# Order of mask and context copy, split of the wait of the scores, and gelu in two halves, in a fused attention and recurrence kernel

## The chip, the core and the metric

One core of one Trainium2 chip. Times are device microseconds of one launch. [...] Each engine runs its own instructions in order and waits on semaphores; the order of every queue is written out by hand in this kernel.

## What is computed

Input x is 64 batches of 64 positions with 256 features, and a condition of 64 x 256. Four layers are added to x one after the other; the change touches the first alone, a transformer layer with self-attention (16 heads of 16, causal), attention on 4 tokens made from the condition, a gate between the two, and a feed-forward with gelu:

```python
scores = einsum('bhqd,bhkd->bhqk', q_is, k_is) * scale + causal
is_ctx = einsum('bhqk,bhkd->bhqd', softmax(scores), v_is) ... @ Wo_is + bo_is
cs_scores = einsum('bhqd,bhkd->bhqk', q_cs, k_cs) * scale
cs_ctx = einsum('bhqk,bhkd->bhqd', softmax(cs_scores), v_cs) ... @ Wo_cs + bo_cs
gate = sigmoid(concatenate([is_ctx, cs_ctx], -1) @ Wgate + bgate)
x = ln(z + gate * cs_ctx + (1 - gate) * is_ctx)
x = ln(x + gelu(x @ W1 + b1, approximate=False) @ W2 + b2)
return x @ Wout + bout
```

Layers two and three are a recurrence and an LSTM over the 64 positions, layer four is a linear state recurrence behind a convolution.

## The kernel before

The first layer works on 32 units. A unit is a pair of batches (128 rows); four units make a chunk, eight chunks all. `slots` calls a function `slot(c, p)` for chunk c and pair p on every engine: chunks 0, 1 and 7 and the drain behind them are written out, chunks 2 to 6 are a hardware loop. A slot is a software pipeline: in it, unit u = 4c + p gets its attention, unit u-1 is projected and gated (`projected`), unit u-2 goes up through the feed-forward (`fed`), u-3 comes down (`summed`), and u-4 is closed (`closed`).

TensorE's slot, in order: `scores(c, p)`, down-projection (`ff_down`, L1349), turn of x1 (`turn_x1`, L1302), `project` (L1293 to L1297), `out_proj` (L1360), `transposes` (L1250 and L1254), work for the next chunk (`fold_values` L1186, `key_tile` L1196, `query_tile` L1203, `value_tile` L1215), `pv` (probabilities by values, L1269), up-projection (`ff_up`, L1340), turn of x2 (`turn_x2`, L1302 as well). In slots 1 to 3 of the last chunk `ff_up` stands ahead of `pv`; in the first slots of chunk 0 there is nothing to feed yet.

`scores` writes the main scores of 16 heads (L1235) over PSUM banks 0 and 1 and the cross scores (L1242) into bank 2, which also takes the context (`ctx_ps`, by `pv`) and the transposed cross-probabilities. The main scores are added onto a causal mask that ScalarE writes into banks 0 and 1 beforehand (`seed_mask`, L1704, semaphore `seeded_done`). The transposed probabilities (`pT_ps`) lie in banks 0 and 1 too, so the mask of the next unit waits for both copies of them: `pt0_done` (VectorE, `copy_pT`, L1543) and `pt1_done` (ScalarE, L1687). `scores` waits for the mask, for the copies of the cross-probabilities (`cspt_done`, L1693) and for the copy of the context (`ctx_done`, `copy_context`, L1699). Its last matmul raises `scores_ps`, which the maxima of VectorE (L1514) wait for. `apart` is a step of its own on an engine's queue that counts up a semaphore nobody waits for.

ScalarE's slot, in order: `exps` (L1679, L1681), copies of x1 (L1723), `gate` (a tanh, L1716), `copies` (L1687, L1693), copies for the next chunk (`fold_copy` L1711, `key_tile` L1666), `copy_context`, `seed_mask` of the next unit, `gelu` (eight instructions, L1741, into `hT`, semaphore `gelu_done`), copies of x2 (L1731). In slots 1 to 3 of the last chunk `copy_context` stands behind gelu. The table of functions is changed by ACT_TABLE_LOAD ahead of gelu (L1741) and of the exponential (L1679). The down-projection of a unit waits for its first four gelus, then in its middle for the other four.

Of the kernel before, what the change touches and what calls it, by code (L numbers as in the profile page):

```python
# [29 lines left out]
PAIRS = CB // 2  # L30
UNITS = NCH * PAIRS
FF = 4 * D
FT = FF // P
# [7 lines left out]
def cond_resid_kernel(nc, a, out):  # L41

    ctx = ExitStack()
    with ctx:
        def sem(name):
            return ctx.enter_context(nc.semaphore(name))
# [88 lines left out]
        def col(name, k):  # L135
            c = COL[name] + k
            return cols[:, c:c + 1]
# [75 lines left out]
        cspt_done = sem("cspt_done")  # L213
        ctx_done = sem("ctx_done")
# [25 lines left out]
        def count(value):  # L240

            return max(value, 0) if isinstance(value, int) else value

        def apart(eng):


            eng.sem_inc(passed, 1)
# [72 lines left out]
        u = carve(4, CN)  # L320
# [789 lines left out]
        def _(pe):  # L1110
# [108 lines left out]
            def scores(c, p):  # L1219
                u = PAIRS * c + p  # L1220
                if p == 0:
                    pe.wait_ge(qt_done, KT * (c + 1))
                    pe.wait_ge(ld_kbd, 16 * HG * (c + 1))
                    pe.wait_ge(kcsbd_done, KT * (c + 1))

                pe.wait_ge(seeded_done, u + 1)
                pe.wait_ge(cspt_done, 2 * u)
                pe.wait_ge(ctx_done, u)
                apart(pe)
                for g in range(KT):  # L1230
                    for r in range(2):
                        rows = slice(64 * r, 64 * r + 64)
                        for half in range(2):
                            b = 2 * p + half
                            mm(s_ps[half * 64:half * 64 + 64, r, g * 256:(g + 1) * 256],  # L1235
                               qT[rows, g, b * T:(b + 1) * T],
                               k_bd[rows, g, :, b * T:(b + 1) * T], start=False, stop=g == 1,
                               skip_group_check=True)
                for g in range(KT):
                    for half in range(2):  # L1240
                        b = 2 * p + half
                        x = mm(cs_ps[half * 64:half * 64 + 64, g * 32:(g + 1) * 32], qT[:, g, b * T:(b + 1) * T],  # L1242
                               kcs_bd[:, g, :, b * NK:(b + 1) * NK], start=True, stop=True)
                x.then_inc(scores_ps, 1)
# [413 lines left out]
        @block.scalar  # L1658
        def _(act):
            ac = act.activation  # L1660

            def key_tile(n, g):
                if g == 0:
                    act.wait_ge(ld_kbd, 16 * HG * n)
                act.wait_ge(kq_ps, 4 * n + g + 1)
                ac(kT[:, g, :], psum[:, 4 + g, :], ACT.Identity, bias=col("bk_is", g)).then_inc(kt_done, 1)  # L1666

            def values(n):
                act.wait_ge(pv_ps, count(PAIRS * n - 2))
                act.wait_ge(v_ps, 2 * n + 1)  # L1670
                for half in range(2):
                    for h2 in range(2):
                        dst, src = values_of(0, half, h2)
                        ac(dst, src, ACT.Copy).then_inc(v0_done, 1)

            def exps(c, p):
                u = PAIRS * c + p + 1
                act.wait_ge(sub_done, u)
                ac(e, e, ACT.Exp, scale=SCALE).then_inc(exp_done, 1)  # L1679
                act.wait_ge(cssub_done, u)  # L1680
                ac(cs_e, cs_e, ACT.Exp, scale=SCALE).then_inc(csexp_done, 1)  # L1681

            def copies(c, p):
                u = PAIRS * c + p
                act.wait_ge(pt_ps, u + 1)
                act.wait_ge(pv_ps, u)
                ac(pT[:, 4:8, :], pT_ps[:, 4:8, :], ACT.Copy).then_inc(pt1_done, 1)  # L1687
                if first_slot(c, p, 0):
                    act.wait_ge(zero_done, 2)
                act.wait_ge(a_ps, u)  # L1690
                for half in range(2):
                    d = slice(half * 64, half * 64 + 64)
                    ac(cs_pT[d, d], cspT_ps[:, d], ACT.Copy).then_inc(cspt_done, 1)  # L1693

            def copy_context(c, p):
                u = PAIRS * c + p
                act.wait_ge(pv_ps, u + 1)
                act.wait_ge(a_ps, u)
                ac(ctxT, ctx_ps, ACT.Copy).then_inc(ctx_done, 1)  # L1699

            def seed_mask(u):
                act.wait_ge(pt0_done, u)
                act.wait_ge(pt1_done, u)
                ac(s_ps.rearrange("p a (h k) -> p (a h) k", k=T), mask_f.unsqueeze(1).broadcast_to([P, H, T]), ACT.Copy  # L1704
                   ).then_inc(seeded_done, 1)

            def fold_copy(c):
                act.wait_ge(vw_ps, c + 1)
                act.wait_ge(st_vw, 64 * c)
                for r in range(2 if since(c, 1) else 0, 4):  # L1710
                    ac(vw_stage[:, r, :], psum[:, 4 + r, :], ACT.Copy).then_inc(vw_done[r // 2], 1)  # L1711

            def gate(q, i):
                act.wait_ge(abias_done, PAIRS * q + i + 1)
                g = proj3[:, 2 * D:3 * D]
                ac(g, g, ACT.Tanh, scale=0.5).then_inc(th_done, 1)  # L1716

            def copy_x1(q, i):
                u = PAIRS * q + i
                act.wait_ge(x1t_ps, u + 1)  # L1720
                act.wait_ge(ff_ps, 2 * u)
                for k in range(KT):
                    ac(x1T[:, k, :], x1_places(u)[k], ACT.Identity, bias=col("ln1_b", k),  # L1723
                       scale=col("ln1_g", k)).then_inc(x1t_done, 1)

            def copy_x2(q, i):
                u = PAIRS * q + i
                act.wait_ge(x2t_ps, u + 1)
                act.wait_ge(wout_ps, u)
                for k in range(1 if x1_last(u) else KT):  # L1730
                    ac(x2T[:, k, :], x2_places(u)[k], ACT.Identity, bias=col("ln2_b", k),  # L1731
                       scale=col("ln2_g", k)).then_inc(x2t_done, 1)

            def gelu(q, i):
                u = PAIRS * q + i
                act.wait_ge(c_ps, u)
                for f in range(FT):
                    if f % 4 == 0:
                        act.wait_ge(ff_ps, 2 * u + f // 4 + 1)
                    c0 = COL["b1"] + f  # L1740
                    ac(hT[:, f, :], psum[:, 6 + f // 4, f % 4 * P:(f % 4 + 1) * P], ACT.Gelu,  # L1741
                       bias=cols[:, c0:c0 + 1]).then_inc(gelu_done, 1)

            def slot(c, p):
                projected, fed, summed = (back(c, p, lag) for lag in (1, 2, 3))
                last = not before(c, NCH - 1)
                if first_slot(c, p, 0):
                    fold_copy(0)
                if opens(c):
                    exps(c, p)  # L1750
                if first_slot(c, p, 0):
                    values(0)
                if fed:
                    copy_x1(*fed)
                if projected:
                    gate(*projected)
                if opens(c):
                    copies(c, p)
                    if p == 1 and not last:
                        fold_copy(c + 1)  # L1760
                    if p == 2 and not last:
                        key_tile(c + 1, 0)
                    if not last or p == 0:
                        copy_context(c, p)
                    if p < 3 or not last:
                        seed_mask(PAIRS * c + p + 1)
                if fed:
                    gelu(*fed)
                if opens(c) and last and p > 0:
                    copy_context(c, p)  # L1770
                if summed:
                    copy_x2(*summed)
                if opens(c):
                    if p == 2 and not last:
                        key_tile(c + 1, 1)
                    if p == 3 and not last:
                        values(c + 1)

            act.wait_ge(half_done, 2)
            act.wait_ge(ld_first, LD_FIRST)  # L1780
            for g in range(KT):
                key_tile(0, g)
            act.wait_ge(ld_cond, LD_COND)
            seed_mask(0)
            slots(act, slot)
            act_tail(act)

# [126 lines left out]
```

## Time and profile before

| | before |
|---|---|
| median of three runs | 963.5 us (961.48 to 964.22) |
| profiled execution | 963.51 us |
| its span, first to last instruction | 961.7 us |
| mean granted clock of TensorE | 0.992 |
| busy: PE, PEld | 925.2 us (96%), 793.0 us (82%) |
| busy: DVE, ACT, POOL | 548.0 us (57%), 517.3 us (54%), 214.4 us (22%) |
| chain that ended last, by engine | PE 76%, DVE 9%, ACT 5%, issue 4% |

Times on the timeline run from the start of the span. The transformer layer's slots run from 23 to about 600 us, the recurrences from there to about 920, the last layer's end behind them. PEld is the loading of weights, which overlaps the matmuls. A float32 matmul of the kernel is recorded as two. The idle time in brackets is that of the engine ahead of the row, and behind the arrow stands what ended it.

### The profile page before, as it was taken

What the parts mean: (1) busy time and instruction counts of PE and PEld (TensorE: products, weight loads), DVE (VectorE), ACT (ScalarE), POOL (GpSimd) and SP (SyncE); (2) the same over time, 40 slices, a digit from 0 to 9 for tenths busy, and PEclk for the clock granted to TensorE, in tenths of its full rate; (3) what the DMA queues carried; (4) which work ended last, traced back from release to release, by engine and by line L of the source; (5) the groups of instructions that cost most, each with busy time, mean ns of one, the idle gap of its engine ahead of it and who ended that gap; (6) DMA issues with size and microseconds to landing.
All of it is one profiled execution on the core that took longest, in us unless ns stands there. A gap on an engine that the chain in (4) does not pass through costs nothing.

```text
span 961.7 us, 33848 instructions
## 1 busy us (share of the span) xinstructions
PE 925.2 (96%) x13620; PEld 793.0 (82%) x13620; DVE 548.0 (57%) x1326; ACT 517.3 (54%) x1238; POOL 214.4 (22%) x333
## 2 busy tenths in 40 slices
PE   9789999999999999999999999999999999999896
PEld 5557788878888878878878878999999999999555
DVE  3664766856766766766766754234434433443456
ACT  1354675665765756657666553444444444444373
POOL 2031222222322222232231222211111111111242
PEclk9899999999999999999999999999999999999999
DMA  9621222221321322122221013112212100000005
GB/s 303 186 68 22 67 67 45 78 66 36 104 47 45 85 44 85 46 44 87 51 56 47 1 43 110 31 43 46 46 37 48 35 15 15 14 14 20 11 2 175
DMA packets 73309, 57.37 MB, mean 60 GB/s; under 512 B 42656, under 2 KB 57888, under 8 KB 73248
## 3 DMA queue, kind: packets, MB, share of 16 engines
q1 hardware_dynamic: 73248, 56.52, 22.4%
q8 instruction: 43, 0.70, 0.3%
q14 instruction: 18, 0.15, 0.0%
HBM read 35.39 MB, written 12.71 MB: 50 GB/s over the span
## 4 chain that ended last, share of the span: by engine, by line
PE 76%; DVE 9%; ACT 5%; issue 4%; POOL 0%; DVEq 0%; ACTq 0%; POOLq 0%
PE psum L474 30%; PE psum L1340 11%; PE psum L1349 8%; PE psum L1235 3%; PE psum L1203 3%; PE psum L1215 2%; PE psum L1196 2%; PE psum L1250 2%; PE psum L1360 2%; PE psum L1293 2%; PE psum L1296 2%; PE psum L1269 2%; DVE arena L1534 1%; DVE arena L1528 1%; PE psum L1302 1%
## 5 line engine op out<-in xcount | busy, mean ns | idle before, releaser
L474 PEld LDWEIGHTS psum<-arena 128*64 128x64 f32 x7728 | 289.9, 137 | 1.9 <-DVE arena L687 1.5
L474 PE MATMUL psum<-arena 128*64 128x64 f32 (+1 forms) x7728 | 290.9, 238 | 0.1
L1340 PE MATMUL psum<-arena 128*128 128x128 f32 x1024 | 124.2, 280 | 3.6 <-DVE arena L1573 2.0
L1340 PEld LDWEIGHTS psum<-arena 128*128 128x128 f32 x1024 | 118.4, 194 | 6.7 <-issue 2.2
L1349 PE MATMUL psum<-arena 128*128 128x256 f32 x512 | 119.5, 387 | 1.0 <-ACT arena L1741 1.0
L1349 PEld LDWEIGHTS psum<-arena 128*128 128x128 f32 x512 | 95.2, 191 | 14.1 <-ACT arena L1741 1.2
L1514 DVE TENSOR_REDUCE arena<-psum 128x16 f32<-128x1024 f32 x32 | 39.2, 1224 | 104.5 <-PE psum L1242 104.4
L1820 POOL TENSOR_TENSOR arena<-arena 128x256 f32<-128x256 f32 x32 | 23.4, 732 | 281.1 <-DVE arena L1551 281.1
L810 ACT ACTIVATE arena<-psum 128x256 f32<-128x256 f32 x64 | 24.7, 385 | 100.3 <-PE psum L474 100.3
L1741 ACT ACTIVATE arena<-psum,arena 128x128 f32<-128x128 f32 x256 | 71.5, 373 | 5.1 <-PE psum L1340 4.7
L667 DVE TENSOR_TENSOR arena<-arena 128x128 f32<-128x128 f32 x64 | 18.9, 296 | 86.6 <-ACT arena L810 86.6
L1716 ACT ACTIVATE arena<-arena 128x256 f32<-128x256 f32 x32 | 13.3, 417 | 95.3 <-DVE arena L1551 95.3
L1528 DVE TENSOR_REDUCE arena<-arena 128x16 f32<-128x1024 f32 x32 | 39.0, 1220 | 34.7 <-ACT arena L1679 34.7
L1679 ACT ACTIVATE arena<-arena 128x1024 f32<-128x1024 f32 x32 | 33.9, 1058 | 42.9 <-DVE arena L1521 42.9
L1837 POOL TENSOR_TENSOR arena<-arena 128x1 f32<-128x1 f32 x64 | 38.3, 599 | 80.1 <-DVE arena L1584 80.1
L929 POOL COPY arena<-arena 128x256 f32 (+1 forms) x32 | 21.9, 687 | 139.2 <-DVE arena L680 135.9
L935 POOL COPY arena<-arena 128x128 f32 (+1 forms) x64 | 27.1, 423 | 114.6 <-DVE arena L695 114.6
L827 ACT ACTIVATE psum<-arena 128x512 f32<-128x512 f32 (+1 forms) x96 | 45.0, 510 | 0.1
L1235 PE MATMUL psum<-arena 64*64 64x256 f32 x512 | 36.5, 402 | 6.7 <-ACT arena L1699 3.6
L1741 ACT ACT_TABLE_LOAD x30 | 38.5, 1283 | 4.8 <-PE psum L1340 4.3
L1534 DVE TENSOR_TENSOR arena<-arena 128x1024 f32<-128x1024 f32 x32 | 39.2, 1225 | 1.1
L1521 DVE TENSOR_TENSOR arena<-psum,arena 128x1024 f32<-128x1024 f32 x32 | 38.9, 1215 | 0.0
(160 smaller groups left out, 1548.1 us busy)
## 6 DMA issues: line engine op xcount, KB each, us to landing
arena<-in_xT SPq DMA_DIRECT2D x16, 512.0 KB, 4.2
vw_dram<-arena SPq DMA_DIRECT2D x32, 256.0 KB, 3.7
arena<-vw_dram SPq DMA_DIRECT2D x64, 128.0 KB, 2.7
arena<-arena SPq DMA_DIRECT2D x64, 64.0 KB, 2.4
arena<-in_x_nat SPq DMA_DIRECT2D x8, 512.0 KB, 4.0
arena<-arena SPq DMA_DIRECT2D x128, 32.0 KB, 2.9
arena<-taps_dram SPq DMA_DIRECT2D x16, 256.0 KB, 3.5
out<-arena SPq DMA_DIRECT2D x16, 256.0 KB, 3.1
```

Source lines behind the costliest of these rows:

```text
L474: x = mm(psum[COLS * c:COLS * c + COLS, bank, at:at + n], w[:, COLS * c:COLS * c + COLS], src, start=False, stop=stop, skip_group_check=True)
L827: return ac(psum[:, bank, 0:n * P].rearrange("p (g b) -> p g b", b=P), rows.unsqueeze(2).broadcast_to([P, n, P]), ACT.Copy)
L1235: mm(s_ps[half * 64:half * 64 + 64, r, g * 256:(g + 1) * 256], qT[rows, g, b * T:(b + 1) * T], k_bd[rows, g, :, b * T:(b + 1) * T], start= ...
L1340: x = mm(psum[:, 6 + half, j * P:(j + 1) * P], w1[:, k, f * P:(f + 1) * P], x1T[:, k, :], start=k == 0, stop=k == 1)
L1349: x = mm(psum[:, 6, 0:D], hT[:, k, :], w2[:, k, :], start=k == 0, stop=k == FT - 1)
L1514: dve.tensor_reduce(nmax, s3, AX.X, ALU.max).then_inc(nmax_done, 1)
L1521: tt(e3, s3, nmax.unsqueeze(2).broadcast_to([P, H, T]), ALU.subtract).then_inc(sub_done, 1)
L1528: dve.tensor_reduce(rsum, e3, AX.X, ALU.add).then_inc(rsum_done, 1)
L1534: tt(e3, e3, rinv.unsqueeze(2).broadcast_to([P, H, T]), ALU.mult).then_inc(p_done, 1)
L1679: ac(e, e, ACT.Exp, scale=SCALE).then_inc(exp_done, 1)
L1741: ac(hT[:, f, :], psum[:, 6 + f // 4, f % 4 * P:(f % 4 + 1) * P], ACT.Gelu, bias=cols[:, c0:c0 + 1]).then_inc(gelu_done, 1)
L1837: tt(rstd[:, w:w + 1], ve[:, w:w + 1], neg_half, ALU.pow).then_inc(scaled, 1)
```

## The change

In `scores`, the waits for `cspt_done` and `ctx_done` move from the front to the place between the main and the cross scores, with an `apart` of their own. On ScalarE, `seed_mask` of the next unit comes ahead of `copy_context`. `gelu` takes a half as an argument, and in slots 1 to 3 of the last chunk `copy_context` stands between its halves; elsewhere the halves follow each other.

```diff
--- before.py
+++ after.py
@@ -1224,8 +1224,6 @@
                     pe.wait_ge(kcsbd_done, KT * (c + 1))
 
                 pe.wait_ge(seeded_done, u + 1)
-                pe.wait_ge(cspt_done, 2 * u)
-                pe.wait_ge(ctx_done, u)
                 apart(pe)
                 for g in range(KT):
                     for r in range(2):
@@ -1236,6 +1234,9 @@
                                qT[rows, g, b * T:(b + 1) * T],
                                k_bd[rows, g, :, b * T:(b + 1) * T], start=False, stop=g == 1,
                                skip_group_check=True)
+                pe.wait_ge(cspt_done, 2 * u)
+                pe.wait_ge(ctx_done, u)
+                apart(pe)
                 for g in range(KT):
                     for half in range(2):
                         b = 2 * p + half
@@ -1731,10 +1732,10 @@
                     ac(x2T[:, k, :], x2_places(u)[k], ACT.Identity, bias=col("ln2_b", k),
                        scale=col("ln2_g", k)).then_inc(x2t_done, 1)
 
-            def gelu(q, i):
+            def gelu(q, i, half):
                 u = PAIRS * q + i
                 act.wait_ge(c_ps, u)
-                for f in range(FT):
+                for f in range(4 * half, 4 * half + 4):
                     if f % 4 == 0:
                         act.wait_ge(ff_ps, 2 * u + f // 4 + 1)
                     c0 = COL["b1"] + f
@@ -1760,14 +1761,16 @@
                         fold_copy(c + 1)
                     if p == 2 and not last:
                         key_tile(c + 1, 0)
+                    if p < 3 or not last:
+                        seed_mask(PAIRS * c + p + 1)
                     if not last or p == 0:
                         copy_context(c, p)
-                    if p < 3 or not last:
-                        seed_mask(PAIRS * c + p + 1)
                 if fed:
-                    gelu(*fed)
+                    gelu(*fed, 0)
                 if opens(c) and last and p > 0:
                     copy_context(c, p)
+                if fed:
+                    gelu(*fed, 1)
                 if summed:
                     copy_x2(*summed)
                 if opens(c):
```

## Rows read from the trace of the kernel before

**Rows 1.** Waits of PE: who waited for whom, us in total, times, longest.

```profile
PE psum L1235 <- ACT arena L1699: 3.6, 2, 1.8
PE psum L1235 <- ACT psum L1704: 3.2, 2, 1.7
```

**Rows 2.** Groups by line, PE, 80 to 520 us: busy, mean ns | idle before.

```profile
L1235 PE MATMUL psum<-arena 64*64 64x256 f32 x400 | 27.4, 389 | 0.0
```

**Rows 3.** Timeline of a looped slot: start, us, engine, line, operation, count.

```profile
258.89 0.39 ACT L1699 ACTIVATE arena<-psum 128x256 f32<-128x256 f32 x1
...
259.16 1.05 ACT L1704 ACTIVATE psum<-arena 128x1024 f32<-128x1024 f32 x1
...
262.40 0.38 PE L1302 MATMUL psum<-arena 128*128 128x128 f32 x2
...
262.71 1.09 PE L1235 MATMUL psum<-arena 64*64 64x256 f32 x16
...
263.74 0.43 PE L1242 MATMUL psum<-arena 128*64 128x32 f32 x8
```

**Rows 4.** Timeline of the last chunk, slot 1 into slot 2 (unit 30).

```profile
534.64 1.03 ACT L1704 ACTIVATE psum<-arena 128x1024 f32<-128x1024 f32 x1 [0.38 <-DVE arena L1543]
...
536.98 2.18 ACT L1741 ACTIVATE arena<-psum,arena 128x128 f32<-128x128 f32 x8
...
537.47 0.44 PE L1302 MATMUL psum<-arena 128*128 128x128 f32 x2
...
539.00 0.43 ACT L1699 ACTIVATE arena<-psum 128x256 f32<-128x256 f32 x1
...
539.69 1.09 PE L1235 MATMUL psum<-arena 64*64 64x256 f32 x16 [1.78 <-ACT arena L1699]
...
541.19 1.22 DVE L1514 TENSOR_REDUCE arena<-psum 128x16 f32<-128x1024 f32 x1 [3.62 <-PE psum L1242]
...
543.71 1.06 ACT L1679 ACTIVATE arena<-arena 128x1024 f32<-128x1024 f32 x1 [2.27 <-DVE arena L1521]
...
544.63 0.38 PE L1302 MATMUL psum<-arena 128*128 128x128 f32 x2
```

**Rows 5.** Timeline of the last chunk, slot 3 (unit 31).

```profile
555.87 1.67 PE L1235 MATMUL psum<-arena 64*64 64x256 f32 x16 [1.78 <-ACT arena L1699]
...
562.38 0.38 PE L1302 MATMUL psum<-arena 128*128 128x128 f32 x2
```

**Rows 6.** Windows: length, busy PE, PEld, DVE, ACT, POOL, PEclk, DMA share, GB/s.

```profile
37.00:38.00 1.00, 0.75 (x8) 0.62 (x12) 0.00 (x0) 0.11 (x1) 0.00 (x0) 0.50 0.75 225
557.00:558.00 1.00, 1.00 (x16) 0.51 (x8) 0.00 (x0) 0.61 (x1) 0.00 (x0) 0.50 0.00 0
```

**Rows 7.** Timeline of chunk 0, slot 0 into slot 1 (unit 1).

```profile
33.97 0.44 ACT L1693 ACTIVATE arena<-psum 64x64 f32<-64x64 f32 x2
...
34.67 1.08 PE L1269 MATMUL psum<-arena 128*32 128x64 f32 x32 [1.23 <-ACT arena L1693]
...
37.25 1.99 PE L1235 MATMUL psum<-arena 64*64 64x256 f32 x16 [1.50 <-ACT psum L1704]
...
39.86 1.23 DVE L1514 TENSOR_REDUCE arena<-psum 128x16 f32<-128x1024 f32 x1 [4.00 <-PE psum L1242]
```

**Rows 8.** Timeline of chunk 0, VectorE ahead of the maxima of unit 2.

```profile
53.30 0.41 DVE L1588 TENSOR_SCALAR arena<-arena 128x256 f32<-128x256 f32 x1 [0.67 <-POOL arena L1837]
```

**Rows 9.** Timeline of a looped slot, the transposes on PE.

```profile
255.44 1.04 PE L1250 MATMUL psum<-arena 128*128 128x128 f32 x8
256.31 0.27 PE L1254 MATMUL psum<-arena 128*64 128x128 f32 x1
```

**Rows 10.** The page's costliest groups: busy, mean ns | idle before.

```profile
L1741 ACT ACT_TABLE_LOAD x30 | 38.5, 1283 | 4.8 <-PE psum L1340 4.3
```

**Rows 11.** Timeline of ScalarE in the drain.

```profile
579.15 0.42 ACT L1716 ACTIVATE arena<-arena 128x256 f32<-128x256 f32 x1 [2.78 <-DVE arena L1551]
580.90 1.14 ACT L1741 ACTIVATE arena<-psum,arena 128x128 f32<-128x128 f32 x4 [1.33 <-PE psum L1340]
```

## The prediction

> **What bounds the kernel now.** I read the page's busy shares first (they stand in the table of the section on the profile): TensorE is busy nearly throughout, the other engines for little more than half of the span. An edit can therefore pay only where TensorE stands still, so the next view is the waits of TensorE. Two kinds of waits stand in front of the score matmuls (line 1235): two times 1.8 us for the copy of the context (L1699), 3.6 us together, and two times some 1.6 us for the mask (L1704), 3.2 us together [rows 1]. That is all that the edited order can be blamed for. Where these four lie is asked next. Between 80 and 520 us, 25 score groups, the same line has an idle time of 0.0 us [rows 2]. So the looped middle has nothing to gain, and the timeline of one of its slots says why: context copy and mask are written at 258.89 and 259.16, the scores that need them start at 262.71, directly behind the turn of x2 (L1302), because the up-projection of the feed-forward lies between [rows 3]. The four waits lie in the two ends of the run: slots 0 to 2 of chunk 0, and slots 2 and 3 of the last chunk.
>
> **The change part by part.** The sum is made against the profiled execution, 963.51 us (span 961.7 and 1.8 around it), which is also the median of the three runs, 963.5.
>
> *Last chunk, gelu cut in two.* Here the up-projection stands ahead of the product with the values, so only two transposes separate that product from the next scores. Before unit 30 TensorE's turn of x2 starts at 537.47; the scores start at 539.69, after the eight gelus (536.98) and the context copy (539.00, 0.43 us) [rows 4]. In the looped slot the same two steps follow each other by 0.31 us (262.40 to 262.71) [rows 3]. The mask is no obstacle: it was written at 534.64, 1.03 us long [rows 4]. After the change the main scores wait for that mask alone and can start near 537.85: 1.8 us earlier, the idle time that the row gives as 1.78.
>
> What is late next? The cross scores need the copy. The gelus start every 0.25 us (eight from 536.98 to 539.00), so with four ahead of it the copy moves from 539.00 to about 538.00 and ends at 538.43. From a copy's end to the first matmul behind it TensorE took 0.26 us (539.43 to 539.69) [rows 4], so cross scores could start at 538.7; they are due 1.03 us behind the main ones (262.71 to 263.74 [rows 3]), at 538.88. The wait is covered by 0.2 us; if that cover went, each further tenth would cost a tenth. The second half of gelu ends 0.3 us later than now, near 539.5; the down-projection begins behind the cross scores, near 539.3, with the first half, and needs the second one only in its middle. VectorE had waited 3.62 us for the cross scores and the exponential 2.27 us for VectorE [rows 4]: both cover a shift of 1.8. So 1.8 us is won before unit 30, and the same before unit 31, where the idle time is again 1.78 [rows 5]. Sum so far 3.6.
>
> *The clock behind the second wait.* At unit 30 scores to the end of the down-projection took 539.69 to 544.63, 4.94 us [rows 4]; at unit 31 it took 555.87 to 562.38, 6.51 us [rows 5]. The difference, 1.57 us, is the clock: the granted clock stands at 0.50, the 1.2 GHz level, from 557 to 558 [rows 6], and it fell just after the idle time of 1.78. If that idle time goes, I take the fall to go with it: 1.57 us. The ends are 0 (the clock falls anyway) and 1.57.
>
> *Unit 1, the mask ahead of the copy.* The product with the values of unit 0 runs from 34.67 to 35.75; then copy and mask follow one another on ScalarE and the scores start at 37.25, after 1.50 us of waiting for the mask [rows 7]. ScalarE is free at 34.41 (33.97 and 0.44), while that product runs. Written first, the mask (1.03 us [rows 4]) ends at 35.44, before the product does, and the scores start near 35.80: 1.45 us earlier. The copy still follows the product and lands near 36.2 (35.75 and 0.43), long before the cross scores want it, near 37. VectorE had waited 4.00 us for these scores [rows 7], so the chain of softmax moves with them. The clock makes this uncertain: it is at 0.50 here as well [rows 6], and these scores took 1.99 us, against 1.09 in the loop [rows 3, 7]. If the clock comes back earlier too, 0.90 more is won (2.35); if the earlier work only runs slow for longer, 0.90 is given back (0.55). I take 1.45, as the scores start while the clock is down in either case.
>
> *Unit 2.* The mask no longer follows the copy, so it moves up by 0.27 us, the step between the two (258.89 to 259.16 [rows 3]). But VectorE normalises until 53.71 (53.30 and 0.41) and then goes straight on to the maxima [rows 8], so an earlier score hits a busy engine. I take 0; the ends are 0 and 0.27. Unit 3 is behind a key tile and gains nothing.
>
> *The loop.* Mask and copy change places on ScalarE with their total unchanged; the mask's own condition (both transposed copies) is a condition of the value product too, so it never waits longer than the copy did. On TensorE the wait for copy and cross-probabilities, with a semaphore step of its own, now stands between the main and the cross scores, 31 times; one step more per slot than before. The nearest row is the group of transposes, which is cut in the same way by a wait and a step ahead of its last one: eight transposes take 1.04 us from 255.44, the ninth follows at 256.31, with no idle time [rows 9]. So I cost it at 0. The dear end is what a wait costs TensorE when it must start anew, 0.26 us (539.43 to 539.69 [rows 4]): 8.1 us over 31 units. I go with the cheap end because in the loop the signals are old: the copy is done at 259.28, 3.4 us ahead of the scores at 262.71 [rows 3].
>
> *A reload of the tables.* Putting a copy between gelus could force a table load, 1.283 us each [rows 10]. Against it stands that the gelu at 580.90, the next work of ScalarE behind a tanh at 579.15, waits for TensorE alone and starts with no load ahead of it [rows 11]; so other functions do pass between gelus. I take 0; the dear end is a rival below.
>
> Sum: 1.8 + 1.8 + 1.57 + 1.45 = 6.6 us. 963.5 - 6.6 = **956.9 us**. Everything behind (the recurrent part and the tail) waits for the last of these units, and moves along.
>
> **The rivals.** *The clock falls as before, or somewhere else.* Only the 1.57 goes, 958.5. For it: two idle times of the same 1.78 us had a fall after one and none after the other [rows 4, 5], so idle time alone doesn't decide it. Against it: with the two idle times gone, nothing in that stretch looks like a pause. The Trainium skill, page TensorE: Matmul & The Clock Gate, section What's actually happening, says that the place at which the clock changes shifts from run to run with the phase at the kernel's start. By that rule not every run of the kernel before need hold this fall, and the median would gain 5.0 rather than 6.6; one profiled run can't show it.
>
> *A table load between the halves.* One load of 1.283 us in the slots before units 30 and 31 pushes the exponential behind it, whose idle time of 2.27 has 0.47 left once the scores come 1.8 earlier: 0.8 shows twice, 958.5. Against it is the gelu without a load [rows 11]. The Trainium skill, page ScalarE: Activation LUTs, section Rules for kernel authors, asks that all work of one table set be done before the next, and gives about 2.7 us for every switch; by that figure 2.2 would show twice and the time would be 961.4. The trace's own load is 1.283.
>
> *The wait shows in part.* If the step between the two kinds of scores costs 0.1 us, 31 of them take back 3.1: 960.0. For it: each slot changes the tile there from 64x64 to 128x64 [rows 3], which the transposes don't do in theirs as sharply (128x128 to 128x64). Against it: those transposes, without idle time [rows 9].
>
> *The wait moves instead of going.* The cross scores wait for the copy as the scores did, VectorE starts hardly earlier, and of the 3.6 us in the last chunk a third is left, of unit 1's 1.45 half: 1.9 us, 961.6. Against it stands the cover of 0.2 us there and of nearly 1 us in unit 1.
>
> *Slower.* The wait costs its full price in the loop, where today nothing waits: 0.26 us in each of 31 units, 8.1 against 6.6, so 965.0. It decides from 0.21 us per unit on (6.6 by 31). Only a restart after idle time has shown such a price, so TensorE would have to stand still at each of these waits.
>
> **How the numbers follow.** Forecast as summed 0.51; clock 0.18; table load 0.03; wait in part 0.13; wait moves 0.10; slower 0.05. About 0.3%, 2.9 us, is what a measurement of this kernel can tell from no change, so faster means below 960.6. The first four cases lie there: 0.85. The fifth and most of the last lie within: 0.13; slower by more than that, 0.02. The range reaches down to 955.0 (an earlier clock at unit 1, 0.90, unit 2's 0.27, and what the other ends leave) and up to 961.0, the wait in part at 960.0 with some of unit 1's 0.90 given back: the first four cases, less their edges.
>
> **What would show it.** Right: in the waits of TensorE the two lines of L1699 and L1704 in front of the scores are gone; scores of units 30 and 31 start within 0.4 us of the turn of x2; the clock stays at 1.00 from 556 on; scores of unit 1 start by 36; the looped slots keep their lengths. Wrong: idle time in front of the cross scores (then the copy is late); slots of the loop longer by a tenth or more each (then the wait has a price); a table load between the gelus.

## The result, and the profile after

The changed kernel takes 955.22 us (median of five runs, 951.93 to 957.81) against 963.5 us (961.48 to 964.22). Runs of both on the same chip give a ratio of 0.9907, with a 95% interval of 0.9888 to 0.9925: 9.0 us less, between 7.2 and 10.8. The forecast was 6.6 us less, with 955.0 as the lower end of its range; 0.9907 of 963.5 is 954.5. The direction and most steps came as forecast, the gain was larger.

The profiled execution took 951.93 us, the fastest of the five, with a span of 950.1. The page's busy shares of the kernel after (in the rows PE is TensorE, PEld its loading of weights, DVE VectorE, ACT ScalarE, POOL GpSimd and SP SyncE):

```profile
span 950.1 us, 33865 instructions
PE 919.2 (97%) x13620; PEld 788.6 (83%) x13620; DVE 547.8 (58%) x1326; ACT 518.5 (55%) x1238; POOL 214.0 (23%) x333
```

TensorE does the same 13620 matmuls and is busy 6 us less for them (925.2 before). The mean granted clock of the profiled execution is 0.999, where it was 0.992; I put these 6 us down to the clock, so only the rest of the 11.6 us between the two spans can come from waits that went.

Waits of TensorE in the kernel after, whole run (who waited for whom, us in total, times, longest):

```profile
PE psum L1341 <- DVE arena L1574: 2.0, 1, 2.0
...
PE psum L1233 <- ACT psum L1705: 1.4, 1, 1.4
...
PE psum L1303 <- DVE arena L1589: 1.0, 2, 0.7
```

The diff shifts the lines by one or two: the main scores are now L1233, the cross scores L1243, the context's copy L1700, the mask L1705, the gelu L1742. Of the four waits of [rows 1] one is left, the mask of unit 2 (1.38 us, 1.66 before); so the prediction's sign that both lines in front of the scores would be gone came only in part. No line of the cross scores stands among the waits: the wait that the change added ends nowhere last.

Timeline of the last chunk, into unit 30, after (start, us, engine, line, operation; it answers to [rows 4]):

```profile
528.06 1.03 ACT L1705 ACTIVATE psum<-arena 128x1024 f32<-128x1024 f32 x1 [0.37 <-DVE arena L1544]
...
530.40 1.14 ACT L1742 ACTIVATE arena<-psum,arena 128x128 f32<-128x128 f32 x4
...
530.89 0.44 PE L1303 MATMUL psum<-arena 128*128 128x128 f32 x2
...
531.26 1.09 PE L1233 MATMUL psum<-arena 64*64 64x256 f32 x16
...
531.41 0.40 ACT L1700 ACTIVATE arena<-psum 128x256 f32<-128x256 f32 x1
...
531.68 1.17 ACT L1742 ACTIVATE arena<-psum,arena 128x128 f32<-128x128 f32 x4
...
532.28 0.42 PE L1243 MATMUL psum<-arena 128*64 128x32 f32 x8
...
535.28 1.06 ACT L1680 ACTIVATE arena<-arena 128x1024 f32<-128x1024 f32 x1 [0.43 <-DVE arena L1522]
```

The main scores follow the turn of x2 by 0.37 us, where they followed it by 2.22. The copy comes 1.01 us behind the first gelu (forecast 1.02), stands between two groups of four with no table load, and ends at 531.81; the cross scores start 1.02 us behind the main ones with no idle time. The exponential still waits 0.43 us for VectorE (forecast 0.47): the cover held.

Groups by line in the middle of the run, after, PE from 100 to 515 us, 24 units, 20 of them in the hardware loop (busy, mean ns | idle before; the first answers to [rows 2]):

```profile
L1233 PE MATMUL psum<-arena 64*64 64x256 f32 x384 | 26.3, 389 | 0.0
...
L1243 PE MATMUL psum<-arena 128*64 128x32 f32 x192 | 10.2, 228 | 0.0
```

To see where the time went I take from each trace the distance between the starts of the scores of following units (the start of their first weight load). In us:

| stretch | before | after | less |
|---|---|---|---|
| start to unit 0 (loads) | 23.41 | 22.72 | 0.69 |
| unit 0 to 1 | 13.82 | 12.04 | 1.78 |
| 1 to 2 | 14.75 | 12.91 | 1.84 |
| 2 to 3 | 15.08 | 15.36 | -0.28 |
| 3 to 4 | 23.02 | 21.41 | 1.61 |
| 4 to 5 | 18.03 | 17.10 | 0.93 |
| 5 to 29 (24 units, 20 in the loop) | 415.40 | 415.39 | 0.01 |
| 29 to 30 | 16.16 | 14.33 | 1.83 |
| 30 to 31 | 16.18 | 14.34 | 1.84 |
| 31 to the recurrent part | 46.71 | 45.38 | 1.33 |
| from there to the end | 359.16 | 359.16 | 0.00 |

Five of these rows are in the forecast (units 1, 2, 30, 31 and the stretch behind 31). Those for units 4 and 5 are not. The first row is not the change's: in the ten profiled kernels of this document unit 0 starts between 22.21 and 23.58 us, under either order.

### The profile page after: what moved, and what is told of

Its sections match the earlier page's. It is cut to its first block, busy times and chain, and to the rows that moved or that the text cites. A ratio compares the mean times of both kernels' runs of the same rounds, so it can differ in the third digit from the quotient of the medians.

```text
span 950.1 us, 33865 instructions
## 1 busy us (share of the span) xinstructions
PE 919.2 (97%) x13620; PEld 788.6 (83%) x13620; DVE 547.8 (58%) x1326; ACT 518.5 (55%) x1238; POOL 214.0 (23%) x333
## 4 chain that ended last, share of the span: by engine, by line
PE 78%; DVE 9%; issue 4%; ACT 4%; POOL 0%; DVEq 0%; ACTq 0%; POOLq 0%
PE psum L474 31%; PE psum L1341 11%; PE psum L1350 8%; PE psum L1233 3%; PE psum L1203 3%; PE psum L1215 2%; PE psum L1196 2%; PE psum L1251 2%; PE psum L1361 2%; PE psum L1294 2%; PE psum L1297 2%; PE psum L1270 2%; PE psum L1303 1%; DVE arena L1535 1%; DVE arena L1529 1%
## 5 line engine op out<-in xcount | busy, mean ns | idle before, releaser
L1341 PE MATMUL psum<-arena 128*128 128x128 f32 x1024 | 122.6, 278 | 3.9 <-DVE arena L1574 2.0
L1341 PEld LDWEIGHTS psum<-arena 128*128 128x128 f32 x1024 | 116.7, 192 | 7.1 <-ACT arena L1724 2.3
L1350 PEld LDWEIGHTS psum<-arena 128*128 128x128 f32 x512 | 94.7, 190 | 13.5 <-ACT arena L1742 0.7
L1742 ACT ACTIVATE arena<-psum,arena 128x128 f32<-128x128 f32 x256 | 71.8, 372 | 13.9 <-PE psum L1341 13.6
L667 DVE TENSOR_TENSOR arena<-arena 128x128 f32<-128x128 f32 x64 | 18.9, 296 | 86.6 <-ACT arena L810 86.6
L669 DVE TENSOR_TENSOR arena<-arena 128x128 f32<-128x128 f32 x64 | 18.8, 294 | 33.5 <-ACT arena L812 33.5
```

The costliest lines, as they stand in the source:

```text
L1341: x = mm(psum[:, 6 + half, j * P:(j + 1) * P], w1[:, k, f * P:(f + 1) * P], x1T[:, k, :], start=k == 0, stop=k == 1)
L1350: x = mm(psum[:, 6, 0:D], hT[:, k, :], w2[:, k, :], start=k == 0, stop=k == FT - 1)
```

## The experiments

Eight kernels: each of the three edits alone, two of them without the third (two pairings), both orders with TensorE's pauses filled, and one that goes further. The third pairing, mask and cut without the split wait, was not run.

**Both orders with the pauses filled.** The clock is in dispute: is the gain beyond the order (units 2 and 4, the stretch behind 31) the clock? The first kernel keeps the old order and puts spare identity matmuls into TensorE's pauses around units 1, 2, 30 and 31; their results are used by nothing.

```
def fill(bank, at, n):
    for _ in range(n):
        mm(psum[:, bank, at:at + P], ident, ident, start=True, stop=True, skip_group_check=True)
...
if isinstance(u, int) and u in (1, 2):
    fill(3, 256, 6)
if isinstance(u, int) and u in (30, 31):
    pe.wait_ge(abias_done, u - 1)
    fill(5, 0, 7)
...
if first_slot(c, p, 0) or first_slot(c, p, 1):
    fill(3, 256, 5)
```

The first two groups stand ahead of the scores, the last one ahead of the transposes; more stand behind the transposes of slot 0 and ahead of the up-projection of units 0 and 1.

> The kernel before, with its order unchanged, and spare matmuls (identity by identity, into bank columns that nobody reads) put into the pauses of TensorE in chunk 0 and ahead of the scores of units 1, 2, 30 and 31. Theory A (the clock: pauses of TensorE let its clock fall, at 34, 78 and 556 us in the profile of before, and the falls cost some 6 us there): the pauses stay, the falls go, 956 to 958 us, mean granted clock 0.998 or more, little spread. Rival B (the gain of chunk 0 beyond 1.45 us comes from the order of work, not from the clock): spare matmuls bring nothing, 963 to 964 us.

Measured: 960.3 us, ratio 0.9960 (0.9945 to 0.9974), so 3.9 us less with the order of before and more work. That lies between the two expectations: the clock is part of it, but not 6 us. In its profiled execution the recurrent part starts 4.9 us sooner than before (597.66 for 602.55 us), and 2.4 us are lost behind that, in part by a fall of the clock at 911 us; so filling some pauses does not keep a fall from another place. Windows of three kernels around unit 1's scores, which start at 37.25, 36.83 and 34.79 us (length, busy PE, PEld, DVE, ACT, POOL, PEclk, DMA share, GB/s); first the kernel before:

```profile
34.00:36.00 2.00, 1.08 (x32) 0.87 (x32) 1.76 (x5) 0.58 (x4) 0.00 (x0) 0.50 0.01 3
36.00:38.00 2.00, 0.75 (x8) 0.62 (x12) 0.00 (x0) 1.11 (x2) 0.00 (x0) 0.50 0.72 196
```

the old order with filled pauses:

```profile
36.00:38.00 2.00, 2.00 (x29) 1.42 (x28) 0.00 (x0) 0.69 (x1) 0.00 (x0) 1.00 0.69 194
```

and the kernel after:

```profile
34.00:36.00 2.00, 1.85 (x54) 1.26 (x56) 1.11 (x3) 1.03 (x2) 0.00 (x0) 1.00 0.19 64
```

In these windows the granted clock is 0.50, its lower level of 1.2 GHz, in the kernel where TensorE pauses, and 1.00, its upper level of 2.4 GHz, in the two where the pause is filled or gone.

The same filling for the kernel after (the early pauses only, as the late ones are gone there):

> The changed kernel with the same spare matmuls in the pauses that are left to it in chunk 0 (none in the last chunk, which has no pause left). Theory A: all runs come to where the fastest of the changed kernel is, 950.5 to 952.5 us, clock 0.998 or more, and the difference to the filled kernel of before is the removed waiting alone, 5.1 us (1.8 + 1.8 + 1.45). Rival B: 955 us as without them, and a difference to the filled kernel of before of 8 us.

Measured: 956.14 us, ratio 0.9923 (0.9908 to 0.9938): nothing more is won, and theory A's 950.5 to 952.5 did not come, though the mean granted clock of its six runs is 0.9973 (0.9966 in the five of the change). Against the filled kernel before, the two traces differ by the order, and by the fillings ahead of units 1, 30 and 31, which only the old order has: unit 0 to 1 takes 12.04 instead of 13.39 (1.35 less), 1 to 2 takes 13.02 instead of 13.19, 2 to 3 15.25 instead of 15.08, 4 to 5 17.11 instead of 18.03, and units 30 and 31 1.82 less each. The ratios of these two differ by 3.6 us, with some 2 us of uncertainty, their timelines by 5.9 in these rows. That is at the edge of what the ratios allow, so they confirm the direction and not the size.

**One edit alone.** The wait alone:

```
-                pe.wait_ge(cspt_done, 2 * u)
-                pe.wait_ge(ctx_done, u)
                 apart(pe)
...
+                pe.wait_ge(cspt_done, 2 * u)
+                pe.wait_ge(ctx_done, u)
+                apart(pe)
```

> The kernel before with the split of the waits of the scores alone: mask still behind the context copy, gelu uncut. In the last chunk the main scores start 1.8 us earlier, but the cross scores wait for the copy behind the whole of gelu (ends at 539.43), so VectorE starts about 1.0 us earlier before units 30 and 31; unit 1 wins nothing as its mask is late. Both theories: 2.1 us by order. A: the fall at 556 gets rarer, so 960 to 961.5. B: 961.4.

Measured: 960.1 us, ratio 0.9963 (0.9949 to 0.9976). Waits of TensorE, 500 to 580 us, with the wait alone (L1243 is the cross scores):

```profile
PE psum L1243 <- issue: 1.2, 2, 0.6
```

and its timeline at unit 30:

```profile
537.85 2.17 ACT L1742 ACTIVATE arena<-psum,arena 128x128 f32<-128x128 f32 x8
539.86 0.43 ACT L1700 ACTIVATE arena<-psum 128x256 f32<-128x256 f32 x1
...
540.40 0.42 PE L1243 MATMUL psum<-arena 128*64 128x32 f32 x8 [0.59 <-issue]
```

The copy stands behind all eight gelus, and the cross scores start 0.11 us after it ends: the wait has moved onto them, with 0.6 us left of 1.8. The stretches from unit 29 to the recurrent part win 2.4 of the 3.7 us of order that the whole change wins there. The 24 units of the middle take 415.39, so the split wait has no price that shows in the loop.

The cut of gelu alone:

```
-            def gelu(q, i):
+            def gelu(q, i, half):
...
-                    gelu(*fed)
+                    gelu(*fed, 0)
                 if opens(c) and last and p > 0:
                     copy_context(c, p)
+                if fed:
+                    gelu(*fed, 1)
```

> The kernel before with gelu cut in two alone: all scores still wait for the context copy. It ends 1.0 us earlier in slots 1 and 2 of the last chunk (538.43 instead of 539.43), so units 30 and 31 start 1.0 us earlier each, with 0.8 us of pause left. Both theories: 2.0 us by order. A: the fall at 556 gets rarer, so 960 to 961.5. B: 961.5.

Measured: 960.69 us, ratio 0.9971 (0.9957 to 0.9986). Waits of TensorE, 500 to 580 us, with gelu's cut alone:

```profile
PE psum L1235 <- ACT arena L1699: 1.5, 2, 0.7
```

1.5 us are left of the 3.6 of [rows 1]; the slots before units 30 and 31 take 15.12 and 15.15, together 2.1 less. Each of the two edits takes more than half of the same idle time; only both together take it all.

The mask's move alone:

```
-                    if not last or p == 0:
-                        copy_context(c, p)
                     if p < 3 or not last:
                         seed_mask(PAIRS * c + p + 1)
+                    if not last or p == 0:
+                        copy_context(c, p)
```

> The kernel before with the mask ahead of the context copy alone; all scores wait for the copy, gelu is uncut. Theory A (order and clock): unit 1 waits for the copy that follows the mask, so it wins 0.4 to 0.8 us; unit 5 starts 0.9 us earlier against unit 4, since ScalarE, held by the copy until the value product was done, came late to gelu and to the exponential of unit 4; the last chunk stays at 16.2 us between units 29 and 30. By order 1.5 us, so 961.5 to 962. Rival C (unit 5's gain belongs to the split of the wait): unit 5 stays at 18.0 us behind unit 4.

Measured: 960.71 us, ratio 0.9969 (0.9954 to 0.9984). Unit 5 follows unit 4 after 17.11 us (18.03 before), though the wait is not split and gelu is not cut, so rival C is out. Without the split wait, unit 1's scores still wait 0.70 us, now for the copy, and the fall of the clock stays:

```profile
36.60 1.98 PE L1235 MATMUL psum<-arena 64*64 64x256 f32 x16 [0.70 <-ACT arena L1699]
```

Three windows of this kernel around its unit 30 (length, busy PE, PEclk, DMA share, GB/s):

```profile
536.00:538.00 2.00, 0.97 (x35) 1.00 0.00 0
538.00:540.00 2.00, 1.25 (x16) 0.87 0.04 8
540.00:542.00 2.00, 2.00 (x14) 0.50 0.00 0
```

Its two late pauses are nearly those of before (1.78 and 1.61 us, before 1.78 twice), but the clock falls after the first of them; in the kernel before it fell after the second [rows 5, 6]. The Trainium skill, page TensorE: Matmul & The Clock Gate, section What's actually happening, says that the clock's change shifts with the phase at which the kernel starts. This trace agrees: no order is edited between those two units, unit 30's scores start only 0.94 us earlier than before (538.75 for 539.69), and the fall, worth 1.3 us, changed its place.

**The change without one edit.** Without gelu's cut (wait and mask kept):

```
...
-                    gelu(*fed, 0)
+                    gelu(*fed)
                 if opens(c) and last and p > 0:
                     copy_context(c, p)
-                if fed:
-                    gelu(*fed, 1)
```

> The changed kernel without the cut of gelu: the context copy stands behind all of gelu in the last chunk. Theory A: units 1 and 5 as in the changed kernel (12.0 us behind unit 0, 17.1 us behind unit 4), the last chunk as with the wait split alone, 2.4 of 3.7 us won. By order 1.35 + 0.9 + 2.4 = 4.7 us, and the clock of chunk 0 holds more often than before: 956 to 958. Rival C: unit 5 won by the cut of gelu, then it stays at 18.0.

Measured: 955.78 us, ratio 0.9918 (0.9896 to 0.9939). Its trace lacks 1.3 us of the change's gain, 0.65 behind each of units 30 and 31, as with the wait alone; the ratio lies 1.1 us above the change's, inside an uncertainty of some 2.7.

Without the mask's move (wait and cut kept):

```
-                    if p < 3 or not last:
-                        seed_mask(PAIRS * c + p + 1)
                     if not last or p == 0:
                         copy_context(c, p)
+                    if p < 3 or not last:
+                        seed_mask(PAIRS * c + p + 1)
```

> The changed kernel without the mask's move: wait split and gelu cut. Theory A: units 30 and 31 start 14.3 us behind the unit ahead, as in the changed kernel, 3.7 us by order; chunk 0 as before with its pause of 1.5 us ahead of unit 1 and its falls of the clock, unit 5 at 18.0 us: 959 to 960, mean clock 0.994. Rival C: unit 5 at 17.1 us.

Measured: 958.09 us, ratio 0.9951 (0.9933 to 0.9969). So by the ratios the last chunk's part is worth 4.7 us (forecast 5.2) and the mask's move, on top of it, 4.2 (forecast 1.45), with some 2.5 us of uncertainty. This is where the forecast falls short. Timeline of this kernel at unit 1:

```profile
34.50 0.65 PE L1270 MATMUL psum<-arena 128*32 128x64 f32 x32 [1.23 <-ACT arena L1694]
36.66 1.80 PE L1233 MATMUL psum<-arena 64*64 64x256 f32 x16 [1.50 <-ACT psum L1705]
```

and the windows (columns as above):

```profile
34.00:36.00 2.00, 0.65 (x32) 0.52 (x32) 1.59 (x5) 1.01 (x4) 0.00 (x0) 1.00 0.07 14
36.00:38.00 2.00, 1.34 (x16) 0.86 (x16) 0.00 (x0) 0.52 (x1) 0.00 (x0) 0.73 0.65 198
38.00:40.00 2.00, 2.00 (x20) 1.55 (x14) 0.93 (x1) 0.00 (x0) 0.00 (x0) 0.50 0.65 191
```

Here the product of unit 0 still ran at the full clock (0.65 us), the pause of 1.50 us for the mask followed, and then the clock fell.

**One edit more.** In chunk 0 the up-projection is issued early, ahead of the transposes, to fill; in its slot 3 it waits for an addition of VectorE (L1574), 2.0 us, the longest wait left above. This kernel is the change, with the up-projection of that slot behind the value product, as in the loop:

```
-                filling = isinstance(c, int) and c == 0
+                filling = isinstance(c, int) and c == 0 and p < 3
```

> The changed kernel, and in slot 3 of chunk 0 the up-projection stands behind the value product, as it does in the loop, instead of ahead of the transposes, where it waited 1.96 us for VectorE. The transposes can start at 71.9 us of the changed kernel's trace, and query tiles follow; unit 4 starts 1.7 us earlier (19.7 instead of 21.4 us behind unit 3). One pause fewer for the clock to fall in. Theory A: 1.7 us under the changed kernel, 952.5 to 954. Rival D (the pause only moves, to the wait for the probabilities or to unit 5): as the changed kernel, 955.

Measured: 950.2 us (949.16 to 951.47), ratio 0.9858 (0.9837 to 0.9878): faster than both kernels. Its TensorE in slot 3 (timeline; the up-projection is L1341):

```profile
71.37 1.09 PE L1251 MATMUL psum<-arena 128*128 128x128 f32 x8 [0.25 <-DVE arena L1535]
...
72.66 3.70 PE L1203 MATMUL psum<-arena 128*128 128x512 f32 x8
...
76.88 3.84 PE L1341 MATMUL psum<-arena 128*128 128x128 f32 x32
...
82.59 1.09 PE L1233 MATMUL psum<-arena 64*64 64x256 f32 x16
```

and the same up-projection in the change:

```profile
73.59 3.81 PE L1341 MATMUL psum<-arena 128*128 128x128 f32 x32 [1.96 <-DVE arena L1574]
```

The wait is gone; unit 3 to 4 takes 20.08 instead of 21.41, and 4 to 5 takes 16.01 instead of 17.10, together 2.4 us. The ratios differ by 4.7, with some 2.7 us of uncertainty, so the timeline's 2.4 lies inside it, and whether more was won isn't shown. The two profiled spans, 949.7 and 950.1, can't tell: from the recurrent part to the end this profile takes 361.59 us where the change has 359.16, in part because the clock fell there (window of this kernel, columns as above):

```profile
902.00:903.00 1.00, 1.00 (x7) 1.00 (x6) 0.27 (x1) 0.00 (x0) 1.00 (x1) 0.50 0.00 0
```

The profiles of the filled kernel before and of the wait alone have a fall in that tail as well, those of before and after do not; so this edit is not needed for it.

## Why the forecast was right in direction and too small

**Right: the last chunk.** 1.8 and 1.8 were forecast, 1.83 and 1.84 came. Copy, cover and exponential stand where the sum put them. One of the two edits alone gave 2.1 or 2.4 of the 3.7.

**Right: the costs put at nothing.** The 24 units of the middle take 415.40 and 415.39 us, so the wait between the kinds of scores costs 0.00 us per unit, and the rivals "in part" (0.1 per unit) and "slower" (0.26) fall. That is as the argument from the age of the signals had it. A table load between the halves did not come: the page of after still counts 30 loads at the gelu's line. That the wait would move onto the cross scores did come true where gelu wasn't cut, with 0.6 us each, and not in the change.

**Right: units 1 and 2 by order.** Unit 1 was put at 1.45, the filled kernels give 1.35. In the kernel after, the mask is written ahead of the copy and ends at 34.64, as the product of unit 0 ends, and the scores follow that product without a wait:

```profile
33.63 1.01 ACT L1705 ACTIVATE psum<-arena 128x1024 f32<-128x1024 f32 x1
...
33.98 0.65 PE L1270 MATMUL psum<-arena 128*32 128x64 f32 x32 [1.23 <-ACT arena L1694]
...
34.79 1.09 PE L1233 MATMUL psum<-arena 64*64 64x256 f32 x16
```

Unit 2 was put at 0: in the filled pair 0.17 is won ahead of it and 0.17 given back behind it.

**Wrong: "Mask and copy change places on ScalarE with their total unchanged".** I weighed this for TensorE's waits alone, and for the looped slots, and let it hold for slot 3 of chunk 0 ("gains nothing"); of the waits in front of the scores I had said "That is all that the edited order can be blamed for". Their total is unchanged, but the place isn't. There ScalarE is the late engine, in the kernel before:

```profile
88.11 0.39 ACT L1699 ACTIVATE arena<-psum 128x256 f32<-128x256 f32 x1 [3.11 <-PE psum L1269]
88.39 1.02 ACT L1704 ACTIVATE psum<-arena 128x1024 f32<-128x1024 f32 x1
...
90.73 2.18 ACT L1741 ACTIVATE arena<-psum,arena 128x128 f32<-128x128 f32 x8
...
96.35 1.06 ACT L1679 ACTIVATE arena<-arena 128x1024 f32<-128x1024 f32 x1
...
97.44 1.22 DVE L1528 TENSOR_REDUCE arena<-arena 128x16 f32<-128x1024 f32 x1 [3.25 <-ACT arena L1679]
```

and after:

```profile
79.27 1.01 ACT L1705 ACTIVATE psum<-arena 128x1024 f32<-128x1024 f32 x1
82.47 0.38 ACT L1700 ACTIVATE arena<-psum 128x256 f32<-128x256 f32 x1 [2.20 <-PE psum L1270]
...
84.17 2.17 ACT L1742 ACTIVATE arena<-psum,arena 128x128 f32<-128x128 f32 x8
...
89.78 1.06 ACT L1680 ACTIVATE arena<-arena 128x1024 f32<-128x1024 f32 x1
```

Before, ScalarE idles 3.11 us behind its older work until the copy may start, and then works without a pause up to unit 4's exponential, for which VectorE waits 3.25 us. After, the mask goes into that idle time (which shrinks to 2.20), and everything behind the copy comes 0.93 us earlier: unit 4's exponential starts 5.35 us behind its scores instead of 6.28, and unit 5 follows 0.93 us sooner. On TensorE this shows in the down-projection and in the transposes of unit 4, the kernel before:

```profile
91.93 3.72 PE L1349 MATMUL psum<-arena 128*128 128x256 f32 x16 [0.40 <-ACT arena L1741]
...
100.26 1.09 PE L1250 MATMUL psum<-arena 128*128 128x128 f32 x8 [0.60 <-DVE arena L1534]
```

and after:

```profile
93.69 1.09 PE L1251 MATMUL psum<-arena 128*128 128x128 f32 x8 [0.46 <-DVE arena L1535]
```

The transposes start 10.19 us behind unit 4's scores before and 9.25 after, and the down-projection no longer waits for gelu. All four kernels with the mask's move and this slot otherwise unchanged show it (17.10 or 17.11), none of the five without it (18.02 or 18.03) does. The wait stood in the trace of before, as one of VectorE for ScalarE, and as TensorE's own two of 0.40 and 0.60 us; I had read TensorE's waits in front of the scores and no others.

**Wrong: the clock's term.** I counted one fall, the 1.57 at 556 us, and put unit 1's at nothing: "the scores start while the clock is down in either case". They don't. Of the ten profiled kernels the five whose TensorE pauses ahead of unit 1's scores have the clock at 0.50 somewhere between 34 and 42 us, the five where that pause is gone or filled don't. But that pause did not bring every one of these falls. In the kernel before and with the mask alone the clock was down before the pause began, by 34.0 and 34.3 us; with the wait alone and the cut alone it fell within the pause, and in the kernel without the mask's move behind it. Two pauses ahead of it, 1.34 us at the transposes and 1.23 us at the value product, stand in every unfilled kernel, also in the three without a fall there. So the pause goes with a clock that falls or stays down, and one profile of each kernel can't say in what share of the runs. Against the profile of before, filling alone, which fills the two earlier pauses too, wins 0.43 us at unit 1 and 1.56 at unit 2 (14.75 to 13.19), where I had put 0. The fall at 556 gave 1.33; where its windows stood at 0.50 [rows 6], the kernel after has, around its unit 31:

```profile
546.00:548.00 2.00, 2.00 (x29) 1.41 (x21) 0.91 (x1) 1.98 (x8) 0.85 (x2) 1.00 0.03 8
```

For the median the clock's share is found in two ways. Filling alone, with the old order, won 3.9 us; it fills pauses that the change leaves, too. And over all 40 runs of the kernel before, the time falls by 0.66 us for each 0.001 of the mean granted clock (correlation -0.92); the change raised that mean from 0.9921 to 0.9966, 3.0 us by this slope, and by the same line its other 5.6 are order. The trace's order adds up to 1.35 + 0.93 + 1.83 + 1.84 = 5.95, and the forecast's to 5.05. So: order 5.6 to 5.95 for 5.05, clock about 3 for 1.57, and the sum 8.6 to 8.95, inside the measured 7.2 to 10.8. Two limits belong to this. The 8.6 is the difference of the two means by the way the line is used, so only its split is found by it. And with unit 5's 0.93 alone the forecast would have been some 7.5, inside the measured interval as well; so the order's miss is shown, and the clock's larger share rests on the filling and on the line. The line can be tried on the other kernels: it leaves as order 0.4 us for the filled kernel before, 2.4 for the wait alone, 2.3 for the cut alone, 5.1 for wait and mask, 2.9 for wait and cut, and 4.1 for the filled kernel after, where their timelines give 0, 2.4, 2.1, 4.7, 3.7 and 5.9. It is good to one or two us, no better, and 0.9966 lies just beyond the highest clock of the 40 runs, 0.996.

**Not the change's.** Unit 3 to 4 took 1.61 us less in the profiled run, because there the clock fell behind a pause of 1.97 us before, and behind the same pause of 1.96 it did not after. Up-projection of that slot (L1340), kernel before:

```profile
77.61 5.44 PE L1340 MATMUL psum<-arena 128*128 128x128 f32 x32 [1.97 <-DVE arena L1573]
```

Kernels with the mask's move and without it have that fall, and others of both kinds don't. So the profiled pair's 11.6 us overstates the change, which the medians put at 9.0 on the same chip.

**Open.** How much of the clock's 3 us is unit 1's and how much the last chunk's. By the mean clocks the kernel without the mask's move has 1.9 of the 3.0; by the ratios the mask's 4.2 us hold 1.9 beyond its order (1.35 + 0.93). The intervals are some 2 us wide on each side and don't decide it. Nor is it shown which of the pauses ahead of 34 us brings the fall there.

## What to carry to other kernels

Ask of a moved step not only who waits for it, but which idle time of its own engine it now fills, and what stands behind it there without a pause: read the other engines' waits in the short stages too, and follow every wait of the engine that bounds, not only those in front of the edited step. Where TensorE pauses 1 to 2 us, price the pause with the slowed work that can come behind it (here, as an estimate, some 3 us of clock for 5 to 6 us of order), and sum it over all such pauses rather than over those that happened to have a fall in one profile. A wait on a signal that was old cost nothing measurable here (0.01 us over 24 units), so a group's wait could be split and the late half of it given only to the instructions that need it.

## What was not expected of the hardware

Behind pauses of TensorE of 1.2 to 2 us the clock fell in one profile and not in another. Behind a pause of 1.97 us the 32 matmuls of an up-projection took 5.44 us in the kernel before, and behind the same pause of 1.96 us 3.81 in the kernel after; behind two like pauses in one run (1.78 and 1.78 us) it fell once. And over the 40 runs of one unchanged kernel the time goes with the mean granted clock by some 5 us, from 960.5 to 962.0 at 0.995 to 966.3 at 0.987, nearly as much as the whole gain of the order (5.95).
